# The order of three pieces of TensorE's work in a software-pipelined step of a graph network's reverse pass

**Profile.** How to read it: one execution, slowest core, us unless ns; L and a number is a source line. 1 busy time by engine, 2 the same in 40 slices (tenths; PEclk the granted TensorE clock), 3 DMA queues, 4 the chain that set the end, 5 groups by cost and what they waited for, 6 DMA issues and landing times. The chain is left out here.

```text
span 2332.2 us, 31513 instructions
## 1 busy us (share of the span) xinstructions
PE 1817.2 (78%) x7816; PEld 1212.4 (52%) x7816; DVE 1690.9 (72%) x6584; ACT 1082.7 (46%) x3027; POOL 1150.3 (49%) x1193
## 2 busy tenths in 40 slices
PE   1998999895677885577566657999896999779892
PEld 1998888784532221466455554666562222245551
DVE  5665555558978883799688885999794666678772
ACT  0332322230966664355355554666565555434331
POOL 5777777760037777000377750000003777547776
PEclk9676766766788796555587887999896555556655
DMA  4565555540258674244497763232525999723440
GB/s 99 179 189 155 166 152 160 152 135 1 75 186 261 202 200 135 86 149 150 129 250 211 213 178 93 98 98 95 135 89 166 375 340 315 262 58 102 131 136 27
DMA packets 260073, 369.15 MB, mean 158 GB/s; under 512 B 94880, under 2 KB 110898, under 8 KB 259636
## 3 DMA queue, kind: packets, MB, share of 16 engines
q1 hardware_dynamic: 208956, 283.27, 38.5%
q0 software_dynamic: 37632, 67.06, 11.2%
q10 hardware_dynamic: 13304, 16.80, 2.1%
HBM read 223.76 MB, written 147.05 MB: 159 GB/s over the span
## 5 line engine op out<-in xcount | busy, mean ns | idle before, releaser
L688 POOL DMA_INDIRECT ring<-x_t,idx x280 | 267.8, 956 | 687.9 <-SPq L317 603.1
L750 ACT ACTIVATE outr<-z,rn 128x128 f32<-128x128 f32 x784 | 322.7, 483 | 296.7 <-DMA out_dram<-outr,idx 104.2
L688 POOL DMA_INDIRECT ring<-in_x_dram,idx x392 | 378.1, 964 | 137.3 <-issue 115.8
L688 POOL DMA_INDIRECT ring<-hidden_e,idx x196 | 198.2, 1011 | 196.6 <-DVE idx L1618 136.6
L694 POOL DMA_INDIRECT out_dram<-outr,idx x196 | 195.0, 995 | 103.0 <-issue 57.0
L2147 PE MATMUL bank<-DB,z 20*128 20x512 f32 x196 | 201.4, 1129 | 22.6 <-DVE G L1593 7.1
L1758 PEld LDWEIGHTS bank<-W_s,G 65*128 65x128 f32 (+1 forms) x784 | 165.3, 311 | 65.1 <-issue 62.6
L1350 DVE TENSOR_TENSOR_SCAN G<-cont,G,bank 128x512 f32<-128x512 uint8 (+1 forms) x144 | 179.5, 1247 | 8.1 <-PE bank L1827 5.5
L1758 PE MATMUL bank<-W_s,G 65*128 65x128 f32 (+1 forms) x784 | 182.7, 409 | 0.4 <-DVE G L1350 0.4
L704 DVE BATCH_NORM_STATS2 stats<-z 128x6 f32<-128x128 f32 x784 | 171.0, 281 | 5.1
L1172 DVE BATCH_NORM_STATS2 stats<-ring 128x6 f32<-128x128 f32 x196 | 42.6, 280 | 167.5 <-DMA ring<-in_x_dram,idx 158.3
(11 more groups left out here) (415 smaller groups left out, 4404.1 us busy)
## 6 DMA issues: line engine op xcount, KB each, us to landing
hT<-in_x_dram SPq DMA_DIRECT2D x194, 256.0 KB
x_t<-outr SPq DMA_DIRECT2D x147, 256.0 KB, 2.4
ring<-x_t SPq DMA_DIRECT2D x147, 256.0 KB
xsrc_e<-ring SPq DMA_DIRECT2D x49, 256.0 KB, 3.0
xd_e<-ring ACTq DMA_DIRECT2D x49, 256.0 KB, 2.7
ring<-xsrc_e SPq DMA_DIRECT2D x49, 256.0 KB
x_t<-xT SPq DMA_DIRECT2D x49, 256.0 KB
ring<-xd_e SPq DMA_DIRECT2D x49, 256.0 KB
```

The source lines that it names most:

```text
L688: nc.gpsimd.indirect_dma_start(to(c), None, table, bass.IndirectOffsetOnAxis(ap=idx[:, kind, (g + 1) * GT + c:(g + 1) * GT + c + 1].bitcas ...
L750: ins = nc.scalar.activation(to[:, k, :], frm[:, k, :], ACT.Identity, bias=sc[:, k, 1:2], scale=sc[:, k, 0:1])
```

**Timings so far.**

| what | before |
|---|---|
| median of 3 runs | 2332.2 us (2329.56 to 2332.72) |
| the profiled execution: its own time; its span in the trace | 2333.97 us; 2332.2 us |
| TensorE (PE) busy, whole span | 1817.2 us (78%) |
| VectorE (DVE) busy | 1690.9 us (72%) |
| ScalarE (ACT) busy | 1082.7 us (46%) |
| PE busy between 1500 and 1560 us, inside the stage | 59.29 of 60 us, granted clock 1.00 |
| DVE busy there | 55.67 us |
| ACT busy there | 41.47 us |
| stage `f`: first and last matmul of `combine` (L1989) start at | 1427.0 and 1764.4 us |

**Reference program.**

```python
combined = jnp.concatenate([x[dst], edge_attr], axis=-1)
messages = jax.nn.relu(combined @ W1 + b1) @ W2 + b2
agg_sum = jax.ops.segment_sum(messages, dst, num_segments=num_nodes)
count = jax.ops.segment_sum(jnp.ones((messages.shape[0],), dtype=messages.dtype), dst, num_segments=num_nodes)
agg_mean = agg_sum / jnp.maximum(count, 1.0)[:, None]
agg_max = jax.ops.segment_max(messages, dst, num_segments=num_nodes)
agg_max = jnp.where(jnp.isneginf(agg_max), 0.0, agg_max)
out = agg_mean @ Wm + bm + (agg_max @ Wx + bx) + (agg_sum @ Ws + bs)
```

**Change tried.** In the reverse pass TensorE's step goes through the same three functions with the same lags in another order. `hidden` for group g+1 was first in step g; now it is last. The instructions, their operands and their waits are the same.

```diff
@@ f_tensor
-            pipeline(pe, [(-1, hidden), (0, message), (1, combine)])
+            pipeline(pe, [(0, message), (1, combine), (-1, hidden)])
```

**Predicted.** A closed loop through ScalarE, VectorE and TensorE was to bound each of 48 steps: 11.15 us at full clock (2540 us), plus 1.8 us for half clock, 12.95 us a step, 2627 us; predicted 2630 us, range 2530 to 2800.

**Effect.** The kernel now needs 13.2% more time.

The changed kernel takes 2641.39 us (median of 8 runs, 2635.64 to 2645.36), against 2332.61 us before in the same session (2329.56 to 2334.1). The ratio is 1.132, with a 95% interval from 1.1309 to 1.1334: 308.8 us slower, by exchanging the order of three pieces of work that are otherwise the same.

The account below looks back on a forecast made before the run.

Parts of the forecast that it names:

- The main cause: Reverse pass: a loop closes through one step, from ScalarE's message through residual, combination, next first layer and ReLU; 4.34 us more.
- The length of the ring: Reverse-pass step, message to next message: 3.92, 0.87, 5.63, about 0.15 and 0.58 us, 11.15 us at full clock.
- The clock: TensorE idles some 3.7 us ahead of every combination, then runs 3.6 us at half clock: 1.8 us more a step.
- The count: Reverse pass: 48 steps, each 4.34 us longer at full clock, give 208 us; with half clock, 2627 us in all.
- The rival: ScalarE's slack of some 2 us absorbs the ReLU's delay, no loop closes: 2332 us; chance within 0.2%: 0.02.
- Two readings: Old reverse-pass step: TensorE's one gap is 0.89 us ahead of the combination; first layer and ReLU finished while the combination ran.

**Why the prediction was right, and which term was off.**

The forecast was 2630 us, between 2530 and 2800, and slower with a chance of 0.96; the time is 2641.4 us.

**The main cause.** The new order puts the first layer of a group directly ahead of its second layer, one combination later than before. ScalarE works through its list in order and takes that group's ReLU ahead of the previous group's message, norm, columns and means. The means feed the residual, the residual frees the banks of the next combination, and the combination now stands ahead of the first layer. That makes a ring through TensorE, ScalarE and VectorE which has to be gone through once for every group: 13.65 us a step where it was 6.81. Moving nothing but the ReLU behind the means on ScalarE, with TensorE's new order left as it was, brought the kernel from 2641.4 to 2352.3 us, which is 289 of the 309 us. The Trainium skill, "TensorE: Matmul & The Clock Gate", section "Architectural detail: the array is 16× 32×32, not 1× 128×128", calls ScalarE and VectorE "strict FIFO". The trace agrees: the ReLU waited 6.74 us for the first layer, and the message and the norm behind it started only afterwards, 0.58 and 1.15 us after the ReLU's start. With ReLU and message exchanged on ScalarE the ring stayed closed: 2599.9 us, and a step of 12.97 us on average, as only the message had left it.

**The length of the ring.** The forecast added it up from intervals of the old trace: 11.15 us at full clock. With two added matmul instructions a step, placed in the wait to hold the clock up, most of the kernel's steps were 11.12 us, and every third or fourth was 11.38, since the clock still fell now and then, under the added work. That kernel took 2531.6 us, where the forecast had 2540 us. This term held: an interval between starts in the old trace is still good in the new one where the same producer releases the same consumer. From the message to the residual it was 3.93 us in the changed kernel (forecast 3.92), and from there to the combination 0.91 us (forecast 0.87).

**The clock.** The forecast said that a wait of 3.7 us ahead of the combination would bring TensorE to half clock (1.2 GHz), and put 3.6 us of each step there, from the one recovery seen near the end of the stage. It did fall, to 0.50, in a wait of 2.91 us for the residual; the wait was shorter than forecast because TensorE's second layer itself waited 1.45 us, until ScalarE's message had read bank 3, and so ended later. But half clock lasted 5.2 us from the restart, and cost 2.5 us a step and not 1.8. The step was 13.65 us and not 12.95. This term was mis-sized, by 0.7 us a step or 34 us over 48 steps. Holding the clock up with the two added matmul instructions took 109.8 us off the time, so the half clock is about 110 of the 309 us, and the longer ring at full clock the other 199. The Trainium skill, "TensorE: Matmul & The Clock Gate", section "HAM oscillation — how this bites in real kernels", describes a loop in which a wait between bursts makes every burst start on a slow clock. The trace agrees: the first pair of the combination took 1.19 us in both steady steps looked at, against 0.67 us in a steady step before.

**The count.** The forecast took 48 steps, each longer by the steady difference. The measured difference from the first to the last message activation was 310.3 us, and 48 x 6.84 is 328 us. The first and last steps of the changed kernel were shorter than the steady one (11.2 to 12.8 us, and 6.2 us). Also, the kernel before lost 9.6 us once to a load of masks that held up its inputs, which the changed kernel did not. Together this made up for half of the 34 us missed on the clock. So the total is nearer to the forecast (11 us off) than its parts are, and that is luck.

**The rival**, that ScalarE's slack of about 2 us takes up the ReLU's delay and the ring does not close, was refuted: the slack was taken up by nothing. It is a wait of 2.20 us for the norm's statistics in a step of the kernel before, it is 2.20 us in the changed kernel too, and the wait of 6.74 us for the first layer, ahead of the ReLU, came on top. The direct dependence between two layers of one group, first layer to ReLU to second layer, is not the cause either. With the ring opened by the late ReLU it made a step 0.52 us longer, and that kernel cost 20 us in all (ratio 1.0089, interval 1.0067 to 1.0111).

**Two readings.** The forecast took 0.89 us ahead of the combination for a gap of TensorE. That wait is one of its weight loads; the matmuls of the second layer ran meanwhile (start 1552.85, 1.13 us long) and the next matmul started at 1554.06, so the matmul side stood still for about 0.1 us. And before the change not the first layer but only its ReLU ran beside the combination; the first layer came ahead of both. Neither enters the sum.

**What to carry to other kernels.**

When a list of one engine is reordered, go through the in-order lists of the others as well and look for a path that comes back to its start one step later. The order itself cost little here; a ring of producer and consumer costs its whole length in every step, even when the busiest engine is busy for two thirds of the time. Add up the ring from starts in the old trace. Where it leaves TensorE waiting for a few microseconds ahead of a long burst (2.2 to 3.0 us here), work out the burst at half clock too, with a range: the clock was a third of this loss.

**What the runs showed that was not expected.**

The same wait does not cost the same clock every time. In the kernel with ReLU and message exchanged on ScalarE, TensorE waited 2.97 us ahead of every combination looked at, and the four pairs of its widest matmuls still came at different speeds. Two steps from the timeline of TensorE in that run:

```profile
1556.29 1.19 PE L1989 MATMUL bank<-MmMs,G 128*128 128x256 f32 x2 [2.97 <-DVE z L2086]
...
1559.52 0.60 PE L1989 MATMUL bank<-MmMs,G 128*128 128x256 f32 x2
...
1561.27 1.02 PE L1971 MATMUL bank<-big,M1a 128*128 128x512 f32 x2
...
1607.61 1.19 PE L1989 MATMUL bank<-MmMs,G 128*128 128x256 f32 x2 [2.97 <-DVE z L2086]
...
1612.86 1.05 PE L1989 MATMUL bank<-MmMs,G 128*128 128x256 f32 x2
1614.19 1.02 PE L1971 MATMUL bank<-big,M1a 128*128 128x512 f32 x2
```

From the start of the combination to that of the first layer it is 4.98 us in the one and 6.58 us in the other, where 3.59 us was the time at full clock. In the first, pairs are back at 0.60 us from the third on; in the second, even the fourth takes 1.05 us. That spread, 1.6 us, is the spread of the steps from 11.94 to 13.54 us. So one observed recovery, as the forecast used it, fixes a half-clock time only to within some microseconds.

TensorE did more work in less time. The two useless matmul instructions put in each step of the changed kernel, ahead of the combination, are 196 more matmul records, each 685 ns on average, and the total fell by 109.8 us. They did not keep the clock up in every step: about every third or fourth step was 0.26 us longer, and in the three of these looked at it fell around the end of a wait of only 1.45 us for ScalarE and was back before the combination began.

With the old order on TensorE, moving the ReLU on ScalarE from 0.58 us ahead of the message to 3.74 us behind it cost 46 us, through the one bank in which the first layer's result lies. The ReLU has to be in time not only for the second layer of its own group but also for the first layer of the next.
